# Two graph layers in one pass over the adjacency: five short catch-up rounds instead of three, and two stores of kept words four tiles later

### Which function is being tuned?

```python
# layer 0: mean over neighbours, dense, residual, layernorm
x1 = (adj @ x) / deg
x  = layernorm(x + concat([x1, x], 1) @ weight + bias)
# layer 1: attention over neighbours
h  = x @ W.T
e  = (h @ a1)[:, None] + (h @ a2)[None, :]
attn = softmax(where(adj == 0, -inf, e), axis=1)
x  = layernorm(x + attn @ h)
```

### Which lines change?

Tiles 12 to 23 now work in five rounds. A round is (group, first band, bands, first tile, earlier tiles done at each tile): group 0 and group 1 do bands 0 and 1 in tiles 12 to 15, two earlier tiles at each; group 2 does bands 0 to 2 in tiles 16 to 19, one at each; groups 0 and 1 do bands 2 and 3 in tiles 20 to 23, two at each. The finished bands are then 4, 4 and 3 instead of 2, 3 and 4. The sums alternate between two PSUM banks. Each round stores its sums (256 KB); the second rounds of groups 0 and 1 have a place of their own, are loaded at the start of the second stage and added to the first. Unpacking and keeping come after the join of a pair instead of before it. The words of pairs 1 and 0 are stored one group (four tiles) later.

```diff
-    CATCH = 12
-    CAUGHT = [2, 3, 4]
-    CTILES = GROUP * len(CAUGHT)
-    CWORDS = P * max(CAUGHT)
+    ROUNDS = [(0, 0, 2, 12, 2), (1, 0, 2, 14, 2), (2, 0, 3, 16, 1), (0, 2, 2, 20, 2), (1, 2, 2, 22, 2)]
+    CAUGHT = [max(first + bands for g, first, bands, at, by in ROUNDS if g == k) for k in range(FIRST_INLINE)]
+    CWORDS = P * max(bands for g, first, bands, at, by in ROUNDS)
+    SECOND = [k for k in range(len(ROUNDS)) if ROUNDS[k][1] > 0]
+
+    def caught_at(t):
+
+        return [(GROUP * k + c, k, c) for k, (g, first, bands, at, by) in enumerate(ROUNDS) for c in range(GROUP)
+                if t == at + c // by]
...
-        ps_caught = ps_small
+        ps_caught = [ps_small, ps_catT]
...
             def store_caught(k):
                 sp.wait_ge(s_ckept, GROUP * (k + 1))
-                sp.dma_start(part_dram[k], c_part[:, :, :].rearrange("p c f -> p (c f)")).then_inc(s_cst, 16)
+                wait(sp, s_cst, 16 * k)
+                sp.dma_start(part_dram[round_home(k)], c_part[:, :, :].rearrange("p c f -> p (c f)")).then_inc(s_cst, 16)
...
             for g in range(GROUPS - 1):
+                for k in range(len(ROUNDS)):
+                    if GROUP * g < kept_at(k) < GROUP * (g + 1):
+                        store_caught(k)
                 if g >= FIRST_INLINE:
                     store_partial(g)
                 if g >= 2 * PAIRS or g % 2 == 1 and store_of(g) not in KEEP_UNTIL:
                     store_words(store_of(g))
                 for n in KEEP_UNTIL:
-                    if g == KEEP_UNTIL[n] - 1:
+                    if g == KEEP_UNTIL[n]:
                         store_words(n)
-                if 0 <= g - CATCH // GROUP < len(CAUGHT):
-                    store_caught(g - CATCH // GROUP)
+                for k in range(len(ROUNDS)):
+                    if kept_at(k) == GROUP * (g + 1):
+                        store_caught(k)
...
-            sp.wait_ge(s_cst, 16 * len(CAUGHT))
+            sp.wait_ge(s_cst, 16 * len(ROUNDS))
+            for i, k in enumerate(SECOND):
+                sp.dma_start(part_in[:, 5 + i, :], part_dram[round_home(k)]).then_inc(s_partld2[i], 16)
             sp.dma_start(part_in[:, 4, :], part_dram[0]).then_inc(s_partld[4], 16)
...
-            def caught(i):
-                blocks = GROUP * CAUGHT[i // GROUP]
+            def caught(i, k):
+                g, first, bands, at, by = ROUNDS[k]
+                blocks = range(GROUP * bands)
                 if i == 0:
                     pe.wait_ge(s_shift, 1)
                 pe.wait_ge(s_cunp, i + 1)
-                wait(pe, s_ckept, i)
-                contract(pe, ps_caught, c_words[:, i % 2, :], weighted_rows, range(blocks), 0, blocks - 1).then_inc(s_csum, 1)
+                wait(pe, s_ckept, i - 1)
+                contract(pe, ps_caught[i % 2], c_words[:, i % 2, :], weighted_rows[:, GROUP * first:NBLK, :],
+                         blocks, 0, blocks[-1]).then_inc(s_csum, 1)
...
-                if catching(t):
-                    unpack_caught(t - CATCH)
-                if catching(t - 1):
-                    keep_caught(t - 1 - CATCH)
...
                 if joins:
                     check(t // GROUP - 1, 1)
                     join(t // (2 * GROUP) - 1)
+                for i, k, c in caught_at(t):
+                    unpack_caught(i, k, c)
+                for i, k, c in caught_at(t - 1):
+                    keep_caught(i, k)
...
+                for i, k in enumerate(SECOND):
+                    if c == 0 and g == ROUNDS[k][0]:
+                        dve.wait_ge(s_partld2[i], 16)
+                        dve.tensor_tensor(part_in[:, s, :], part_in[:, s, :], part_in[:, 5 + i, :], ALU.add)\
+                            .then_inc(s_pjoin, 1)
+                        dve.wait_ge(s_pjoin, i + 1)
```

More of the change, by code:

```diff
@@ L122, in bass_two_graph_layers @@
     packed_dram = nc.dram_tensor("packed_adj", (STORES, P, TW), u32, kind="Internal").ap()
-    part_dram = nc.dram_tensor("partial_sums", (GROUPS, P, GROUP * HCOLS), fp32, kind="Internal").ap()
+    part_dram = nc.dram_tensor("partial_sums", (GROUPS + len(SECOND), P, GROUP * HCOLS), fp32, kind="Internal").ap()
     h_dram = nc.dram_tensor("g_h_rows", (N, GCOLS), fp32, kind="Internal").ap()
@@ L199, in bass_two_graph_layers @@
         packed_in = adj_flat[:, 0:4 * TW].bitcast(u32).rearrange("p (s w) -> p s w", s=4)
-        part_in = adj_flat[:, 4 * TW:4 * TW + 5 * GROUP * HCOLS].bitcast(fp32).rearrange("p (s n) -> p s n", s=5)
+        part_in = adj_flat[:, 4 * TW:4 * TW + 7 * GROUP * HCOLS].bitcast(fp32).rearrange("p (s n) -> p s n", s=7)
         y_out = edges[:, :, :, :].rearrange("p h r j -> p (h r j)").bitcast(fp32)\
@@ L328, in bass_two_graph_layers @@
         s_partld = [sem(f"partial_landed{s}") for s in range(5)]
+        s_partld2 = [sem(f"partial_of_second_round_landed{g}") for g in range(len(SECOND))]
+        s_pjoin = sem("rounds_added")
         s_unp = sem("unpacked")
@@ L383, in on, with round_home @@
             return 0 <= t - lag < TILES
-        def catching(t):
-            return 0 <= t - CATCH < CTILES
+        def round_home(k):
+            return GROUPS + SECOND.index(k) if k in SECOND else ROUNDS[k][0]
         def inline(t):
@@ L474, in store_caught, with kept_at @@
                 sp.wait_ge(s_ckept, GROUP * (k + 1))
-                sp.dma_start(part_dram[k], c_part[:, :, :].rearrange("p c f -> p (c f)")).then_inc(s_cst, 16)
+                wait(sp, s_cst, 16 * k)
+                sp.dma_start(part_dram[round_home(k)], c_part[:, :, :].rearrange("p c f -> p (c f)")).then_inc(s_cst, 16)
+            def kept_at(k):
+                g, first, bands, at, by = ROUNDS[k]
+                return at + (GROUP - 1) // by + 1
             for g in range(GROUPS - 1):
+                for k in range(len(ROUNDS)):
+                    if GROUP * g < kept_at(k) < GROUP * (g + 1):
+                        store_caught(k)
                 if g >= FIRST_INLINE:
@@ L610, in weighted_hi @@
                 if GROUP * g == CBLOCK:
-                    act.wait_ge(s_cst, 16 * len(CAUGHT))
+                    act.wait_ge(s_cst, 16 * len(ROUNDS))
                 for n in KEEP_UNTIL:
@@ L786, in _ @@
                     second_layer_inline(t)
-                if catching(t):
-                    caught(t - CATCH)
+                for i, k, c in caught_at(t):
+                    caught(i, k)
                 if t == 7:
@@ L1142, in one_tile, with unpack_caught, keep_caught @@
                                          ALU.logical_shift_left if up > 0 else ALU.logical_shift_right, ALU.bitwise_and)
-            def unpack_caught(i):
-                k, c = i // GROUP, i % GROUP
-                words = slice(0, P * CAUGHT[k])
+            def unpack_caught(i, k, c):
+                g, first, bands, at, by = ROUNDS[k]
+                source = words_of_pair[store_of(g)][:, P * first:P * (first + bands)]
                 if c == 0:
-                    dve.wait_ge(s_joined, store_of(k) + 1)
+                    dve.wait_ge(s_joined, store_of(g) + 1)
                 wait(dve, s_csum, i - 1)
-                one_tile(c_words[:, i % 2, words], words_of_pair[store_of(k)][:, words], k, c).then_inc(s_cunp, 1)
-            def keep_caught(i):
+                one_tile(c_words[:, i % 2, 0:P * bands], source, g, c).then_inc(s_cunp, 1)
+            def keep_caught(i, k):
                 dve.wait_ge(s_csum, i + 1)
@@ L1155, in keep_caught @@
                 if i % GROUP == 0:
-                    wait(dve, s_cst, 16 * (i // GROUP))
-                dve.tensor_copy(c_lo[:, :], ps_caught[:, LO:LO + HCOLS]).then_inc(s_clo, 1)
+                    wait(dve, s_cst, 16 * k)
+                dve.tensor_copy(c_lo[:, :], ps_caught[i % 2][:, LO:LO + HCOLS]).then_inc(s_clo, 1)
                 dve.wait_ge(s_clo, i + 1)
-                dve.tensor_tensor(c_part[:, i % GROUP, :], ps_caught[:, 0:HCOLS], c_lo[:, :], ALU.add)\
+                dve.tensor_tensor(c_part[:, i % GROUP, :], ps_caught[i % 2][:, 0:HCOLS], c_lo[:, :], ALU.add)\
                     .then_inc(s_ckept, 1)
```

### Where does the old version spend its time?

The page is one execution under the profiler, slowest core; times in us unless marked ns, Lnnn a source line. Parts: engine busy times, 40 slices in busy tenths (PEclk is TensorE's granted clock), DMA queues, the critical chain, the costliest instruction groups (busy, mean ns, idle before and its releaser), DMA issues.

```text
span 1010.2 us, 22065 instructions
## 1 busy us (share of the span) xinstructions
PE 970.8 (96%) x8727; PEld 866.9 (86%) x8727; DVE 732.5 (73%) x1791; ACT 601.8 (60%) x604; POOL 277.1 (27%) x275
## 2 busy tenths in 40 slices
PE   6899889999999998999999999999999999999996
PEld 6899767888988897888898888888888888888885
DVE  3698887888877786778777676666654986677674
ACT  3988898888878887988868676767421000000000
POOL 4345544333435433434333333332000000000000
PEclk9999989999998999999999999999999999999999
DMA  9999999999999999999999999999421022222101
GB/s 283 394 420 420 421 420 421 419 421 421 421 421 417 420 418 422 415 419 414 410 392 362 420 344 349 341 350 311 159 77 71 22 84 86 90 90 89 34 24 34
DMA packets 50490, 301.70 MB, mean 299 GB/s; under 512 B 6608, under 2 KB 7888, under 8 KB 17360
## 3 DMA queue, kind: packets, MB, share of 16 engines
q0 software_dynamic: 37344, 270.03, 66.9%
q1 hardware_dynamic: 12336, 29.47, 8.7%
q10 hardware_dynamic: 704, 0.75, 0.3%
HBM read 286.46 MB, written 13.76 MB: 297 GB/s over the span
## 4 chain that ended last, share of the span: by engine, by line
PE 61%; DMA 27%; ACT 7%; issue 3%; DVE 2%; POOL 0%; ACTq 0%; DVEq 0%
PE ps_agg L403 33%; DMA adj_in<-in_adj_dram,chunk 26%; PE ps_part L403 22%; ACT edges L585 5%; PE ps_y L403 4%; PE ps_h L752 1%; ACT parts L576 1%; PE ps_h L707 0%; DMA x_all<-in_x_dram 0%; DVE parts L911 0%; PE ps_x1T L745 0%; POOL adj_in L1399 0%; DVE packed L963 0%; DVE edgesT L948 0%; PE ps_y L707 0%
## 5 line engine op out<-in xcount | busy, mean ns | idle before, releaser
L403 PE MATMUL ps_agg<-parts,edgesT 128*128 128x255 f16 (+1 forms) x5240 | 592.3, 274 | 20.3 <-DVE edgesT L948 18.9
L403 PEld LDWEIGHTS ps_agg<-parts,edgesT 128*128 128x128 fp8e4 x5240 | 514.2, 98 | 85.7 <-DVE edgesT L948 24.2
L585 ACT ACTIVATE edges<-adj_in 128x2048 fp8e4<-128x2048 int32 x256 | 481.2, 1905 | 62.8 <-DMA adj_in<-in_adj_dram,chunk 61.2
L1399 POOL DMA_INDIRECT adj_in<-in_adj_dram,chunk x256 | 272.2, 1063 | 430.4 <-ACT edges L585 419.7
L948 DVE STREAM_TRANSPOSE edgesT<-edges 128x512 uint32<-128x512 uint32 x256 | 167.1, 691 | 60.2 <-ACT edges L585 59.6
L403 PE MATMUL ps_part<-parts,edgesT 128*128 128x256 f16 x1664 | 190.2, 273 | 0.3 <-DVE parts L1050 0.3
L403 PEld LDWEIGHTS ps_part<-parts,edgesT 128*128 128x128 fp8e4 x1664 | 162.8, 98 | 18.8 <-DVE parts L1050 0.5
L652 ACT ACTIVATE std<-mean_var,eps 128x1 f32<-128x1 f32 x64 | 18.9, 295 | 226.4 <-DVE mean_var L1224 226.4
L963 DVE SCALAR_TENSOR_TENSOR packed<-edgesT,packed 128x2048 uint32<-128x2048 uint32 x48 | 109.6, 2283 | 1.2 <-DVE packed L959 0.5
L403 PE MATMUL ps_part<-parts,packed 128*128 128x256 f16 x772 | 87.2, 273 | 0.0
L403 PEld LDWEIGHTS ps_part<-parts,packed 128*128 128x128 fp8e4 x772 | 75.6, 98 | 8.7
(11 more groups left out here) (125 smaller groups left out, 655.3 us busy)
## 6 DMA issues: line engine op xcount, KB each, us to landing
adj_in<-in_adj_dram,chunk POOLq DMA_INDIRECT x256
adj_in<-partial_sums SPq DMA_DIRECT2D x16, 256.0 KB, 5.7
out_dram<-edges SPq DMA_DIRECT2D x60, 64.0 KB, 3.3
partial_sums<-partial SPq DMA_DIRECT2D x13, 256.0 KB
packed_adj<-parts SPq DMA_DIRECT2D x2, 1024.0 KB
adj_in<-packed_adj SPq DMA_DIRECT2D x2, 832.0 KB, 5.1
x_all<-in_x_dram POOLq DMA_DIRECT2D x6, 256.0 KB, 13.1
x_all<-in_x_dram SPq DMA_DIRECT2D x6, 256.0 KB, 14.8
```

Source lines behind the costliest of these rows:

```text
L403: done = eng.matmul(bank[:, 0:cols], rows[:, n // BYTES, n % BYTES, :], moving[:, n, :], start=(n == first), stop=(n == last))
L585: act.activation(edges[:, r // 2, r % 2, :], adj_in[:, m % SLOTS, :], ACT.Copy, scale=EDGE[t % GROUP], saturate=False).then_inc(s_conv, 1)
L1399: pool.indirect_dma_start(adj_in[:, m % SLOTS, :], None, adj_chunks, bass.IndirectOffsetOnAxis(chunk[:, 0:1], 0), element_offset=first_row ...
```

### How long did it take before?

| | |
|---|---|
| time, median of 3 runs | 1012.83 us (1010.03 to 1012.96) |
| the profiled execution | 1011.9 us, span 1010.2 us |
| TensorE busy | 970.8 us (96%) |
| VectorE busy | 732.5 us (73%) |
| ScalarE busy | 601.8 us (60%) |
| DMA | 301.70 MB, 299 GB/s over the span |
| chain that ended last | PE 61%, DMA 27%, ACT 7%, issue 3%, DVE 2% |

### What did the forecast say?

The adjacency stream was taken to bound the first stage until about 400 us, TensorE alone after that. 1012.8 - 3.5 (second stage) - 0.6 (stores, net) = 1008.7 us, 8 in 10 between 1005.0 and 1012.5.

### Faster or slower?

The kernel needs nearly the same time, 0.31% less.

| | before | after |
|---|---|---|
| time, median | 1012.89 us (1009.64 to 1014.19, 16 runs) | 1009.08 us (1007.42 to 1011.32, 16 runs) |
| ratio, 95% interval | | 0.9969 (0.9958 to 0.9980) |
| the profiled execution, span | 1011.9 us, 1010.2 us | 1008.32 us, 1006.7 us |
| TensorE busy | 970.8 us | 967.6 us |
| VectorE busy | 732.5 us | 739.0 us |

The changed kernel is faster by 0.31%, 3.1 us (2.0 to 4.3), by the ratio; the medians lie 3.8 us apart. The forecast was 1008.7 us. All ratios go by fast runs alone: two executions of the later sets (1130.63 and 1445.54 us, at a mean granted clock of 0.848 and 0.655) are left out.

A forecast was written before the change was run, and what follows sets the result against it.

The forecast's parts named there:

- The second stage: Second stage, TensorE without a gap: 32 matmuls fewer, worth 3.5 us, all on the path.
- The catch-up matmuls: First stage, tiles 12 to 23: the same 32 matmuls added, 3.5 us, fit into TensorE's 4.0 + 5.9 us of idle time.
- the second idle stretch: First stage, 288 to 400 us: TensorE idle for 5.9 us, counted as room for the added matmuls.
- VectorE's extra 6.8 us: First stage: eight more tiles to unpack, copy and add, 6.8 us; VectorE has 6.7 us free in 160 to 204.
- the forecast's way to a slower kernel: VectorE's 6.8 us precede the next tile's transposes, hold back adjacency buffers, stall the stream: 1016 us; slower given 0.10.
- The two kinds of store: First-stage stream: the 1 MB store moved later, net of two added 256 KB stores, gains 0.6 us.
- The two added stores: First stage: two more stores of 256 KB, 0.5 MB, take 1.2 us of the full stream.
- the move of the 1 MB store: Store issued at 379.87 us goes four tiles later: frees 2.5 us before 400 us, but lands where TensorE is hardly ahead.
- The sum: Whole kernel: 1012.8 - 3.5 (second stage) - 0.6 (stores) = 1008.7 us.

### Why the prediction came out where it did

The main cause: the second stage does 32 matmuls fewer, and TensorE, which runs through it without a gap but for 0.7 us at its start in both kernels, is done 3.49 us sooner (555.66 us instead of 559.15 from tile 39, where it has caught up with the stream for good, to its last matmul). Shortening the second stage alone on the kernel before gave the same 555.66 us; with the changed kernel and the old length of the second stage it was 559.15 us again, and the kernel was not faster (ratio 1.0027, 1.0016 to 1.0037). The first stage gave 0.5 us back (297.34 us instead of 296.81 from tile 11, the last that the change leaves alone, to tile 39). -3.5 + 0.5 = -3.0 us, against -3.1 us (-4.3 to -2.0) measured by the ratio of the times. That these agree to 0.1 us is in part luck: in three of the six experiments the time and the parts of the trace lie 1.5 to 2.4 us apart.

- **The second stage, forecast at 3.5 us, all on the path.** Right, to the tenth: 32 matmuls at 0.109 us each, and 3.49 us in the trace.
- **The catch-up matmuls fit into TensorE's idle time.** Right in the main. All 32 fall into tiles 12 to 15 (the second idle stretch that the forecast counted, 288 to 400 us, lies behind these tiles): TensorE's busy time in 160 to 204 us rose from 40.0 to 42.3 us of 44, while DMA kept moving 421 GB/s. But the catch-up work, forecast to cost nothing, may cost up to 0.9 us, by two comparisons. With one second round left out, so that the first stage had as many matmuls as before, tile 11 to tile 39 became 1.35 us shorter, of which the store that went with it is about 0.5 us (half of what two cost). And the changed kernel with the added stores cut to a sixteenth took 296.38 us there, the kernel before with nothing but the moved stores 295.50 us. These 0.9 us can be the matmuls, VectorE's steps, or both, and were not split.
- **VectorE's extra 6.8 us are hidden.** Right but for what share they have in these 0.9 us; the forecast's way to a slower kernel, that they would stall the stream and give 1016 us, did not happen. Most of them went into time in which VectorE waited for ScalarE's converted quarters. The rows of the view of waits, in 160 to 290 us (total us, times, longest), before and after:

```profile
DVE edgesT L948 <- ACT edges L585: 14.9, 13, 1.8
```

```profile
DVE edgesT L971 <- ACT edges L606: 8.2, 10, 1.6
```

- **The two kinds of store, forecast at a net gain of 0.6 us.** This is the step that failed: in the changed kernel they net a loss of 0.4 us, and the first stage, which was to be 0.6 us shorter by them, is 0.5 us longer. The two added stores were put at 1.2 us and cost 0.96 us: with their bytes cut to a sixteenth, tile 11 to tile 39 was that much shorter. The mis-sized term is the move of the 1 MB store. It was put at 1.8 us (0.6 us of net gain and 1.2 us for the added stores), that is 2.5 us of freed stream less a deduction for where the bytes go, and it was worth 0.57 us: with the stores back in their old place the changed kernel took 297.91 us from tile 11 to tile 39 instead of 297.34. On the kernel before alone the same move was worth 1.3 us. It did free the stream: counted from tile 11, tile 35 came 1.8 us sooner by it in the changed kernel (253.26 us instead of 255.03) and 2.3 us sooner on the kernel before. But at tile 36 TensorE is only just ahead; a load that was under way while the store's bytes moved took 16.66 us in the changed kernel where the one before it took 12.62, and TensorE waited again at tile 38, 0.84 us on the kernel before and 1.10 us on the changed one. By tile 39, 1.0 and 1.2 us of the lead were lost again. The forecast had seen that place and deducted too little for it. How the loss of 0.5 us is shared out depends on where the move is measured: at 1.3 us, on the kernel before, it leaves 0.9 us to the catch-up work, at 0.57 us, in the changed kernel, about 0.1 us. Either way the move was put too high.
- **The sum.** 1008.7 us was forecast, 1009.08 us measured, inside the range that was given. Of the 4.1 us of gain forecast, the traces' parts give 3.0 us; the missing 1.1 us are the first stage's, 1.0 us of them the stores' as measured in the changed kernel.

By the Trainium skill, "DMA: Bandwidth & Descriptors", section "Queues, rings and completion order", each DMA engine takes turns between the queues that have work for it, packet by packet. The changed kernel's trace agrees: from 419 to 421 us the queue of the stores moved 0.47 MB and the queue of the loads 0.40 MB, where the loads alone had moved 0.84 MB from 409 to 411 us. The load under way was stretched to 16.66 us, and to 16.06 us in the kernel before, whose store came earlier.

What stays open is the scatter of the times. The kernel before with nothing but the short second stage was measured 5.2 us faster, where its trace accounts for 3.7 us from tile 11 to the last matmul; the changed kernel with the long second stage 2.7 us slower, where its trace accounts for 0.3 us; and the changed kernel with the stores back 0.4 us faster, where its trace accounts for 2.4 us. Behind the last matmul the traces differ by 0.9 us at most (8.1 to 9.0 us); the stretch ahead of tile 11, the same code in all, ends anywhere from 144.0 to 149.4 us. Whether that explains all three was not shown.

### What carries over to other kernels?

Work that moves from a stage that one engine bounds to a stage that waits for a stream was worth its full price at the first here, 3.5 us, and cost little at the second, at most 0.9 us. Look at its side costs, stored sums above all: they share the DMA engines with the stream, and 1 us went to 0.5 MB of extra stores. A store that is moved out of a full stream can be worth much less than its bytes if it lands where the next engine is hardly ahead of that stream (0.6 and 1.3 us here, for 2.5 us of stream); ask what the slack is at the new place. Where a change is worth 0.3%, cut the traces at events that the change cannot touch and compare the parts: two runs of the same stage agreed to 0.2 us here, where whole runs scattered over 4.6 us.

### What was not expected of the hardware?

The start of the kernel scatters from trace to trace. ScalarE's first conversion of the adjacency, which comes behind the loads and products of `x`, came at 23.61 us in the changed kernel's trace and at 28.57 us in that of the kernel before with the short second stage, with the same code up to there; the ring of six buffers is full until then, and GpSimd's next load waited 12.22 us in the one and 17.18 us in the other. The chain of waits shows the load of `x` that began at 2.79 us in both: it took 7.69 and 13.44 us. Of the 5.0 us, 3.8 are left at tile 11 (144.70 and 148.49 us).

TensorE's clock fell after a wait in one trace and not in another, with waits of nearly the same length. TensorE's windows of the kernel before (PE busy, PEclk, DMA share, GB/s), behind 2.93 us of idle time that ended at 303.56 us:

```profile
303.00:307.00 4.00, 3.44 (x17) 0.50 1.01 418
307.00:311.00 4.00, 4.00 (x27) 0.68 1.01 395
```

and of the kernel before with the short second stage, behind 2.96 us that ended at 305.67 us:

```profile
307.00:311.00 4.00, 4.00 (x39) 1.00 1.01 416
```

With the clock at 0.50 (1.2 of 2.4 GHz) until past 307 us, the 64 matmuls of that tile took 10.09 us instead of 7.15. The second trace has both cases: ahead of its tile 10 a wait of 2.96 us was followed by a clock of 0.50 and 10.06 us for the 64 matmuls. The Trainium skill, "TensorE: Matmul & The Clock Gate", section "HAM oscillation — how this bites in real kernels", describes waits for DMA between matmuls that bring the half clock back; two of these three waits agree, and one ended without it. It cost nothing that can be seen here: tile 11 to tile 39 took 296.81 and 296.64 us in these two.
